# The last step of the layer norm on ScalarE instead of VectorE in a macaron block (feed-forward, attention, feed-forward)

### What is the reference?

```python
def _layernorm(x, axis=-1, eps=1e-05):
    m = jnp.mean(x, axis=axis, keepdims=True)
    v = jnp.var(x, axis=axis, keepdims=True)
    return (x - m) / jnp.sqrt(v + eps)
...
x = x + 0.5 * ffn(_layernorm(x))    # 16 experts (top 2) of width 64, and a shared one of width 352
x = x + attn(_layernorm(x))         # linear attention: running sums of k v over the tokens, 16 heads of 8
x = x + 0.5 * ffn(_layernorm(x))
```

### What does the change do?

ScalarE computes the normalized tile as Identity(x * rstd + shift), with per-partition scale and bias. GpSimd makes shift = (-mean) * rstd with two more 128x4 operations a stage. The statistics stay on VectorE; the places in the slot lists stay the same.

```diff
 # GpSimd
+            pool.memset(minus[:], -1.0).then_inc(s_gpc, 1)
...
                     pool.wait_ge(s_mv[s], u + 1)
                     nc.gpsimd.tensor_tensor(vare[s][:], mv[s][:, :, 1], eps[:], ALU.add).then_inc(s_ve[s], 1)
+                    nc.gpsimd.tensor_tensor(nmean[s][:], mv[s][:, :, 0], minus[:], ALU.mult).then_inc(s_nm[s], 1)
                     pool.wait_ge(s_ve[s], u + 1)
+                    if steady or u > 0:
+                        pool.wait_ge(s_xn[s], u)
                     nc.gpsimd.tensor_tensor(rstd[s][:], vare[s][:], power[:], ALU.pow).then_inc(s_rs[s], 1)
+                    pool.wait_ge(s_nm[s], u + 1)
+                    pool.wait_ge(s_rs[s], u + 1)
+                    nc.gpsimd.tensor_tensor(shift[s][:], nmean[s][:], rstd[s][:], ALU.mult).then_inc(s_sh[s], 1)
 # ScalarE
+            def norm(s):
+                def f(u, i, steady):
+                    act.wait_ge(s_sh[s], u + 1)
+                    if steady or u > 0:
+                        act.wait_ge(s_xt[s], u)
+                    for j in range(NT):
+                        ins = nc.scalar.activation(xn[s][:, j, :], stage_input(s, u)[:, j, :], ACT.Identity,
+                                                   bias=shift[s][:, j:j + 1], scale=rstd[s][:, j:j + 1])
+                    ins.then_inc(s_xn[s], 1)
...
 # ScalarE, start: the first norm stands between the high halves of rw and wg
                     high_half("rw", rw_hl[:, 0, :], rw_s[:])
+                    side["f1.norm"](0, i, steady)
                     high_half("wg", wg_h[:], wg_s[:])
 # VectorE
+                    if steady or u > 0:
+                        dve.wait_ge(s_nm[s], u)      # in stats, before bn_aggr
-            def norm(s):
-                def f(u, i, steady):
-                    dve.wait_ge(s_rs[s], u + 1)
-                    if steady or u > 0:
-                        dve.wait_ge(s_xt[s], u)
-                    for j in range(NT):
-                        ins = nc.vector.tensor_scalar(xn[s][:, j, :], stage_input(s, u)[:, j, :], mv[s][:, j, 0:1],
-                                                      rstd[s][:, j:j + 1], ALU.subtract, ALU.mult)
-                    ins.then_inc(s_xn[s], 1)
```

More of the change, by code:

```diff
@@ L237, in macaron @@
         ones, unused = sb("ones", [P, 1]), sb("unused", [P, 1])
-        power, eps = sb("power", [P, NT]), sb("eps", [P, NT])
+        power, eps, minus = (sb(n, [P, NT]) for n in ("power", "eps", "minus"))
         ident = cst[:, C_ID:C_ID + P]
@@ L249, in macaron @@
         vare = {s: sb(f"vare_{s}", [P, NT]) for s in stages}
+        nmean = {s: sb(f"nmean_{s}", [P, NT]) for s in stages}
+        shift = {s: sb(f"shift_{s}", [P, NT]) for s in stages}
         xn = {s: sb(f"xn_{s}", [P, NT, P]) for s in stages}
@@ L294, in macaron @@
         s_rs = {s: sem(f"{s}_rstd") for s in stages}
+        s_nm = {s: sem(f"{s}_negmean") for s in stages}
+        s_sh = {s: sem(f"{s}_shift") for s in stages}
         s_xn = {s: sem(f"{s}_normed") for s in stages}
@@ L439, in _ @@
             pool.memset(eps[:], EPS).then_inc(s_gpc, 1)
+            pool.memset(minus[:], -1.0).then_inc(s_gpc, 1)
             for s in ffns:
                 pool.memset(ch[s][:].bitcast(F32), 0.0).then_inc(s_gpc, 1)
-            pool.wait_ge(s_gpc, 5)
+            pool.wait_ge(s_gpc, 6)
             def stats(s):
@@ L499, in _ @@
             act.dma_start(wu_s[:], wu).then_inc(s_win["wu"], 16)
-            act.wait_ge(s_gpc, 5)
+            act.wait_ge(s_gpc, 6)
             nc.scalar.activation(unused[:], ones[:], ACT.Silu).then_inc(s_unused, 1)
+            def norm(s):
[7 more added lines that the diff above has]
+                    ins.then_inc(s_xn[s], 1)
+                return f
             def turn(s):
@@ L625, in _ @@
             for s in stages:
-                side[f"{s}.high"], side[f"{s}.copy"] = turn(s), back(s)
+                side[f"{s}.norm"], side[f"{s}.high"], side[f"{s}.copy"] = norm(s), turn(s), back(s)
             for s in ffns:
@@ L661, in f @@
                     ins.then_inc(s_mv[s], 1)
-                return f
-            def norm(s):
-                def f(u, i, steady):
-                    dve.wait_ge(s_rs[s], u + 1)
-                    if steady or u > 0:
-                        dve.wait_ge(s_xt[s], u)
-                    for j in range(NT):
-                        ins = nc.vector.tensor_scalar(xn[s][:, j, :], stage_input(s, u)[:, j, :], mv[s][:, j, 0:1],
-                                                      rstd[s][:, j:j + 1], ALU.subtract, ALU.mult)
-                    ins.then_inc(s_xn[s], 1)
                 return f
@@ L800, in _ @@
             for s in stages:
-                side[f"{s}.stats"], side[f"{s}.norm"], side[f"{s}.low"] = stats(s), norm(s), turn(s)
+                side[f"{s}.stats"], side[f"{s}.low"] = stats(s), turn(s)
                 side[f"{s}.add"] = back(s)
@@ L844, in run @@
                 if not steady and i == -1:
-                    dve.wait_ge(s_gpc, 5)
+                    dve.wait_ge(s_gpc, 6)
                     side["f1.stats"](0, i, steady)
-                    side["f1.norm"](0, i, steady)
                     low_half("rw", rw_hl[:, 1, :], rw_s[:], rw_hl[:, 0, :])
```

### Where does the old version spend its time?

The page is one execution under the profiler, slowest core; times in us unless marked ns, Lnnn a source line. Parts: engine busy times, 40 slices in busy tenths (PEclk is TensorE's granted clock), DMA queues, the critical chain, the costliest instruction groups (busy, mean ns, idle before and its releaser), DMA issues. The chain is left out here.

```text
span 701.0 us, 9032 instructions
## 1 busy us (share of the span) xinstructions
PE 589.9 (84%) x2394; PEld 417.0 (59%) x2394; DVE 598.7 (85%) x1224; ACT 347.2 (50%) x633; POOL 373.7 (53%) x299
## 2 busy tenths in 40 slices
PE   2888778987899888988899888988899888976796
PEld 1675336754666556755676556755576656632574
DVE  4677878999899998899889998899889987887874
ACT  3755214743565445754556435753556444620473
POOL 4545243556644765556644666556735655524452
PEclk9999898999999999999999999999999999988997
DMA  6000000000000000000000000000000000000000
GB/s 208 15 1 0 16 1 1 0 17 0 16 0 1 15 16 0 2 15 0 15 0 0 15 15 0 0 15 0 15 0 0 1 15 2 0 1 0 0 16 15
DMA packets 11325, 7.91 MB, mean 11 GB/s; under 512 B 704, under 2 KB 10912, under 8 KB 11296
## 3 DMA queue, kind: packets, MB, share of 16 engines
q1 hardware_dynamic: 10864, 6.80, 3.1%
q10 hardware_dynamic: 432, 0.78, 0.3%
HBM read 5.48 MB, written 2.10 MB: 11 GB/s over the span
## 5 line engine op out<-in xcount | busy, mean ns | idle before, releaser
L478 POOL TENSOR_TENSOR sc<-sg,cs 128x512 f32<-128x512 f32 x128 | 171.0, 1337 | 143.6 <-ACT cs L571 133.1
L787 DVE TENSOR_TENSOR hl<-h,hh 128x512 fp32r<-128x512 f32 (+1 forms) x176 | 156.1, 887 | 30.5 <-ACT hh L580 29.9
L580 ACT ACTIVATE hh<-h 128x512 fp32r<-128x512 f32 (+1 forms) x176 | 111.0, 631 | 128.6 <-DVE h L796 127.6
L568 ACT ACTIVATE sg<-pg 128x512 f32<-128x512 f32 (+1 forms) x176 | 105.0, 597 | 95.6 <-PE pg L866 94.5
L461 POOL TENSOR_TENSOR prod<-cum,qT 128x512 f32<-128x512 f32 x64 | 96.3, 1505 | 100.6 <-DVE cum L778 84.3
L796 DVE TENSOR_TENSOR h<-pu,sc 128x512 f32<-128x512 f32 (+1 forms) x176 | 119.6, 680 | 6.9 <-POOL sc L478 6.7
L778 DVE TENSOR_TENSOR_SCAN cum<-ones,kv 128x512 f32<-128x512 f32 x64 | 119.5, 1867 | 4.7
L988 PE MATMUL py<-hh,wd_h 128*128 128x512 f32 (+1 forms) x176 | 86.8, 493 | 29.6 <-DVE hl L787 29.6
L478 POOL TENSOR_TENSOR sc<-sg,cs_shared 128x512 f32<-128x512 f32 (+1 forms) x48 | 64.2, 1337 | 58.9 <-ACT sg L568 35.0
L968 PE MATMUL pa<-prod,mix 128*128 128x512 f32 x128 | 68.8, 627 | 16.4 <-POOL prod L461 16.3
L571 ACT ACTIVATE cs<-pc 128x512 f32<-128x512 f32 x128 | 75.9, 593 | 0.6 <-PE pc L1013 0.6
(11 more groups left out here) (146 smaller groups left out, 931.0 us busy)
## 6 DMA issues: line engine op xcount, KB each, us to landing
x_next<-in_x SPq DMA_DIRECT2D x8, 256.0 KB, 2.7
out<-x_out SPq DMA_DIRECT2D x8, 256.0 KB, 2.3
cst<-in_const SPq DMA_DIRECT2D x1, 904.0 KB, 8.2
wg_s<-in_wg SPq DMA_DIRECT2D x1, 688.0 KB, 5.0
wu_s<-in_wu ACTq DMA_DIRECT2D x1, 688.0 KB, 8.5
wd_s<-in_wd SPq DMA_DIRECT2D x1, 640.0 KB, 9.7
cst<-in_const ACTq DMA_DIRECT2D x1, 64.0 KB, 2.9
wq_s<-in_wq SPq DMA_DIRECT2D x1, 64.0 KB, 5.1
```

The lines of the kernel that those rows point to most:

```text
L478: nc.gpsimd.tensor_tensor(sc[0:w, b % BUFS], sg[0:w, b % BUFS], spread_in(b)[0:w], ALU.mult).then_inc(s_sc, 1)
L568: nc.scalar.activation(sg[0:w, b % BUFS], pg[0:w, :], ACT.Silu).then_inc(s_sg, 1)
L580: nc.scalar.activation(hh[0:w, b % BUFS], h32[0:w, b % BUFS], ACT.Copy).then_inc(s_hh, 1)
L787: nc.vector.tensor_tensor(hl[0:w, b % BUFS], h32[0:w, b % BUFS], hh[0:w, b % BUFS].bitcast(F32), ALU.subtract).then_inc(s_hlo, 1)
```

### How long did it take before?

| | before |
|---|---|
| median of three runs | 706.11 us |
| span of the profiled execution | 701.0 us |
| TensorE matmul busy | 589.9 us (84%) |
| VectorE busy | 598.7 us (85%) |
| ScalarE busy | 347.2 us (50%) |
| GpSimd busy | 373.7 us (53%) |
| norm on VectorE, one of 96 instructions, 128x128 | 336 to 338 ns median |
| norm of f1, at, f2 in one steady unit (starts 358.53, 372.48, 424.90 us) | 1.11, 1.79, 2.07 us |
| ScalarE activation, 128x512 SiLU | 597 ns mean |
| period of one steady unit (350.00 to 429.80 us) | 79.80 us |

### What was predicted before the run?

VectorE was fullest, TensorE nearly as full; lateness at the norms in a ring of blocks was taken to decide. 706.1 - 8 x (1.4 gain - 0.7 GpSimd charge) + 1 start = 701.5 us, range 688 to 713.

### Faster or slower?

The kernel now needs 0.75% more time.

| | before | after |
|---|---|---|
| median time | 706.07 us (703.88 to 708.07, 11 runs) | 711.47 us (707.22 to 713.10, 11 runs) |
| ratio to before, 95% interval | | 1.0075 [1.0053, 1.0097] |
| profiled execution: time / span | span 701.0 us | 710.53 / 708.7 us |
| busy VectorE, ScalarE, GpSimd | 598.7, 347.2, 373.7 us | 561.7, 381.9, 384.0 us |
| one unit of the loop | 79.78 us | 82.07 us |

A forecast was written before the change was run, and what follows sets the result against it.

The forecast's parts named there:

- GpSimd's operations: Two added 128x4 operations a stage, 1.06 us, ahead of the block's product and f2's shift; charged 0.7 us a unit.
- ScalarE has room: On ScalarE, the added activations, about 1.0 us a norm with overlap, were taken to fit and charged nothing.
- The size of four activations: On ScalarE, 0.30 us each, estimated from 0.60 us for 512 columns and 0.21 us for 12; about 1.0 us overlapped.
- the row of the variance plus eps: Profile row of GpSimd's existing variance operation, used to price each new 128x4 operation at about 0.53 us.
- The relief: Gain from taking the norms off VectorE: 0.4 us at attention, 0.8 at f2, 0.2 after f1; 1.4 us a unit.
- the full TensorE there: At f1's norm TensorE was busy 6.10 of 6.10 us, so little of VectorE's freed time could come back.
- The ceiling of 4.97 us: Most the change could save a unit: VectorE's three norms of 1.11, 1.79 and 2.07 us; 39.8 us over 8 units.
- The start: At the kernel's start, a single added cost of 1 us, charged once.
- The strongest way to the other side: At f2 the normalized tile comes 1.0 us later and holds TensorE: 710.3 us; slower by over 0.5% got 0.32.

### Why was the prediction wrong?

**The main cause.** The change was to relieve VectorE, and was forecast at 701.5 us; it took 711.47 us against 706.07 us. It put two short GpSimd operations a norm into the one chain that was already tight, and 1.65 us of activations into ScalarE's queue in front of the next block's SiLU. In a unit of the loop GpSimd's operations cost 1.3 us at f2's norm, the activations 1.0 us at f1's and 0.5 us at attention's, and the relief of VectorE gave 0.5 us back: 2.29 us more. Over the five unit-long intervals from the first output to the sixth this cost 10.3 us (409.47 against 399.13 us). With the norm left on ScalarE and only the two GpSimd operations taken away, the kernel took 700.01 us; with f1's norm only moved on ScalarE, to a place where it waits for TensorE anyway, 705.82 us; with both, 696.72 us. The units of these three took 80.79, 81.06 and 79.76 us, where the kernel after took 82.07 and the kernel before 79.78 us. With the two GpSimd operations alone and the norm on VectorE the kernel took 715.47 us. The units bear the argument; the whole times also hold changes of the filling and emptying, told at the end of this part.

**"ScalarE has room": this step failed.** The prediction charged nothing for an estimated 1.0 us of activations a norm, because ScalarE was busy only half the time. The four took 1.65 us, and in a queue that runs in order they stand in front of the SiLU that TensorE's next gate product waits for. At f1 that cost 1.00 us a unit, as much in a kernel whose norm stayed on VectorE and whose ScalarE only did four idle activations at that place. At attention it cost 0.50 us, but there the idle activations cost nothing: it is the normalized tile that comes late (its transposes waited 0.95 us in the kernel after, 0.38 us before). An average share of busy time says nothing of a slot; the slot's own timeline in the kernel before would have shown, at f1, only 0.42 us of waiting, and no place for 1.65 us:

```profile
438.55 0.62 ACT L580 ACTIVATE hh<-h 128x512 fp32r<-128x512 f32 x1
439.59 0.60 ACT L568 ACTIVATE sg<-pg 128x512 f32<-128x512 f32 x1 [0.42 <-PE pg L866]
```

**The size of four activations** was taken as 0.30 us each, overlapping to 1.0 us; the traces show a pitch of 0.39 us and 0.48 us for one (477 to 497 ns). The Trainium skill, "ScalarE: Activation LUTs", section "Rules for kernel authors", budgets about 0.3 us for an activation with a bias pointer and 0.83 ns for each element; for 128 elements an estimate from that page is 0.41 us, and the trace agrees with 0.41 us (1.65 us for four).

**GpSimd's operations: the place was right, the charge too small.** 0.53 us each was forecast, by the row of the variance plus eps, and 0.7 us a unit was charged; they took 0.20 us each at their median and cost 1.3 us a unit: the normalization of f2 started 12.48 us into the unit with them and 11.16 us without. GpSimd worked without a gap there, so f1's two operations, f2's negated mean and the wait between rstd and shift (0.15 us) all stand ahead, and f2's shift took 0.74 us, not 0.20 us. Without those 0.54 us the cost would have been an estimated 0.8 us, near the 0.7 us charged; since the operations were priced at more than twice their length, that nearness is luck.

**What the row hid.** Its mean of 0.53 us is of two kinds. In the kernel before, the addition took 0.20 us in the four of 24 cases (attention's included) in which VectorE's subtraction hl was not running when it began, and 0.55 to 0.66 us in the 20 in which it was. So with the shift in the kernel after: in nine of 24 cases it took 0.73 or 0.74 us, each begun within 0.02 us of an hl of 0.69 us; otherwise 0.20 us. f2's ran from 432.37 to 433.11 us, hl from 432.36 to 433.05 us. The Trainium skill, "SBUF — State Buffer", section "SBUF: two separate sides", says that GpSimd and a VectorE instruction with two SBUF inputs hold a shared port pair in turn, each for its whole length. The traces agree in all these cases, in which GpSimd's operation began second and is the long one. They are less clear for the product sc: in the kernel before, the profile starts one at 426.78 us and hl at 426.89 us, and it is sc that is long (1.95 instead of 1.29 us). No run here isolates the effect.

**The relief** was forecast as 0.8 us at f2, 0.4 at attention and 0.2 at f1. At f2 0.53 us was seen, with GpSimd's operations out of the way. At f1 there was none, as the full TensorE there said. At attention none was left once the tile came from ScalarE. The ceiling of 4.97 us was itself not all work: four instructions that took 1.11 us at f1 took 2.07 us at f2, where GpSimd's product sc ran beside them. VectorE's waits in the loop grew instead, those for the high half from 8.4 to 21.5 us over four units.

**The start** was charged with 1 us. In the profiled executions the first product h came 1.89 us later than before (24.18 against 22.29 us), of which 1.16 us was left at the first output; with the four idle activations on ScalarE and the norm on VectorE the first h was 1.40 us late.

**The strongest way to the other side** was named rightly in kind (f2's tile comes later and holds TensorE, 710.3 us) and carried 0.32 with all that is slower. ScalarE was missing in it. That its 710.3 us lies near the 711.47 us is luck: it counted 3.2 us for eight units and 1 us for the start, where five units of the loop alone cost 10.3 us and the ends gave 4.9 us back.

**What stays open: the ends.** The loop part explains 10.3 us, the measured difference is 5.4 us; so the filling and emptying of the pipeline became about 4.9 us shorter (medians less the loop's part). In the two profiled executions, whose spans lie 7.7 us apart, the filling became 1.2 us longer and the emptying 3.8 us shorter, 123.96 us where it had been 127.76 us.

Two things bear on it. One is relief: in the emptying of the kernel before, VectorE took 3.09, 3.09 and 3.03 us for the three norms, not the 2.07 us of the loop's f2, and the transposes of the first two waited 1.67 us each; in the kernel after, ScalarE took 1.65 us for each of these two and the transposes waited 1.15 and 1.14 us. With VectorE's norm cut to 8 columns and nothing added, the whole became 9.0 us shorter and the loop part only 3.5 us, at the same mean granted clock (0.969). But it is not relief alone: with the idle activations, which relieve nothing, the emptying took 122.84 us, and the whole 703.98 us although each unit was 0.99 us longer.

The other is TensorE's granted clock, which over the loop was 1.00 in both kernels. In the kernel before, soon after the loop, TensorE stood idle for 1.67 us in front of those transposes, and then, busy all the time, was mostly at its lower level (1.2 of 2.4 GHz); in the kernel after it stood idle for 1.15 us at the same place and ran on at full speed. Windows of the kernel before and of the kernel after, each from 14 us behind the sixth output:

```profile
587.24:591.24 4.00, 4.00 (x12) 3.07 (x13) 2.96 (x5) 1.70 (x4) 0.00 (x0) 0.58 0.02 4
```

```profile
598.74:602.74 4.00, 4.00 (x23) 3.39 (x23) 2.73 (x9) 2.97 (x6) 2.59 (x2) 1.00 0.02 4
```

12 instructions of TensorE against 23 in the same time. 4 us at 0.58 lack 1.7 us of full clock. Later dips came in all kernels, at other places. Over all executions the mean granted clock was 0.968 in the kernel before (23 beside the experiments) and 0.974 in the kernel after (11); taken over the span that is an estimated 22.5 and 18.4 us short of full clock. How much of this difference of 4.1 us was on the path is not shown, and no run separated clock from work.

### What carries over to other kernels?

Before moving work to a half-idle engine, look at the exact slot: what stands behind it in that engine's queue, and who waits for that. The same 1.65 us were free in front of a wait of 2.33 us and cost 1.0 us a unit one slot part later. And a helper operation of 0.2 us on a third engine costs more than its length if that engine's chain has no gap: count everything that queues in front of the last consumer, from both stages. Before a row's mean prices a new operation, look at its single cases and at what the neighbouring engine did in the long ones. And read the loop and the ends apart: here the ends hid half of what the loop had lost.

### What did the runs show of the hardware?

Activations of 128x128 with per-partition scale and bias took 0.48 us each at a pitch of 0.39 us; VectorE's instructions for the same tile took 0.34 us, and hardly less (0.28 us) for 8 columns instead of 128. GpSimd's 128x4 multiplication took 0.20 us and so did its 128x4 addition of eps, unless VectorE's hl (128x512, both inputs in SBUF) was already running; then they took 0.55 to 0.74 us. Its 128x4 power took 1.01 us. Where hl met GpSimd's 128x512 product, either hl took 1.75 instead of 0.68 us or the product 1.95 instead of 1.29 us. So the price of an instruction of one of these two engines depended on what the other was doing.
